# Audio-tower layer in float32: transposing normalised tokens whole and splitting them into high and low parts on the way out of PSUM

## The chip, the core and the metric

One NeuronCore of a Trainium2 chip runs the whole kernel. The metric is the device time of one execution in microseconds, the median over several runs.

## The reference

Input `x` is (128, 125, 192): 128 clips of 125 tokens with 192 features. Three stages follow.

```python
# tokens: keep the 87 highest scores of each clip, in order of score
xn = (x - mu) * rsqrt(var + eps) * gamma + beta
scores = einsum('bnd,d->bn', xn, w) + b
h = take(x, top_k(scores, 87))
# attention: 12 heads of 64, on the layer-normalised tokens
h = h + softmax(q k^T / 8) v @ w_out + b_out        # q, k, v = layernorm(h) @ w_qkv
# experts: one shared and three routed (two chosen per token), hidden width 384
n = layernorm(h)
h = h + silu(n @ gate) * (n @ up) @ down  [shared]  + the routed ones, weighted
```

Everything is float32. The kernel splits the operands of its projections: a value becomes a rounded high part (type float32r) and the rest, and a product is a sum of matmuls over the parts.

## The kernel before

**Tiling.** 32 groups of 4 clips each; a group has 4 x 87 = 348 kept tokens, held as 3 tiles of 116 tokens (partitions) by 192 features. A projection contracts over features, so it needs the tokens with features on the partitions: 192 features are 128 plus 64. The tile `xT` (and `yT` for the experts) is 128 x 4 x 348: slot 0 the high part of features 0 to 127, slot 3 their low part, slot 1 the high part of the last 64 features, twice (partitions 0 to 63 and 64 to 127), slot 2 their low part, twice. The weights are laid out to match (`w_hi`, `w_lo`, `w_rest`; list TERMS at L223), so that one projected block is five matmuls.

**How `xT` is made.** DVE normalises the tokens into `xn` (`normalise_tile`, L818). ACT copies `xn` rounded into `xs` columns 0 to 191 (`high_part_tokens` L590, `high_part_experts` L596; 576 elements per partition). POOL subtracts: `xn` minus the rounded value into columns 192 to 383 (`low_part`, L1097 and L1098). PE transposes three blocks of 128 columns of each of 3 tiles, nine transposes (`to_features`, L365), into three PSUM banks. ACT copies two of the banks out (`features`, L606), DVE the third, which holds the high parts in 64 partitions and the low parts in the other 64 and has to be written twice each: four copies of 64 x 348 (L826).

**Two such places per group.** The *x site* is `tokens_to_features(g + 1)` for the next group's attention; it stands in PE's order after the loop over head pairs and before the last eight down projections of the experts. The *y site* is `experts_to_features(g)`, inside `project(g + 1)` behind its block 12, for this group's experts. So there are 32 x sites (the first in the prologue) and 32 y sites (the last one on its own, in the tail).

**Order.** Each engine runs a sequence written out by hand, in program order, in a software pipeline over groups: step g does the attention of group g, the experts of group g - 1 and the projections of group g + 1. The semaphores are counters that each engine waits on. The first two steps and the last ones are written out, a loop over registers runs the others. In a step, seven rounds k = 0 to 6 interleave six pairs of heads (scores, row maximum on DVE L843, exponentials on ACT L624, transposed weights PE L435 and their copy ACT L631, PE L452) with twelve gate and up blocks (PE L475; DVE L859 and L865 finish one; ACT rounds it at L643; POOL takes the low part at L1165). PE may start gate/up block c only when DVE has finished block c - 2. ACT's high part of the next tokens stands at the head of round 5. After the rounds come the x site, eight of the twelve down projections (L493; each from the fifth on needs DVE's `combine` L887 of four before), the output projection (L509), and `project` for the next group (18 blocks, L403 and L406, with the y site and the first scores, L427, inside).

Of the kernel before, what the change touches and what calls it, by code (L numbers as in the profile page):

```python
# [5 lines left out]
ALU = mybir.AluOpType  # L6
# [45 lines left out]
def audio_tower_kernel(nc, x, gamma, beta, tok_w, tok_b, w_qkv, w_out, b_out, sh_gate, sh_up, sh_down,  # L52
# [49 lines left out]
    with ExitStack() as ctx:  # L102
        def sb(name, shape, dt=F32):
            return ctx.enter_context(nc.sbuf_tensor(name, shape, dt))

        def sem(name):
# [35 lines left out]
        acc = sb("acc", [TT, NT, 2 * D])  # L142
        xn = sb("xn", [TT, NT, D])
        xs = sb("xs", [TT, NT, 3 * 128], F32R)
        lst = sb("lst", [TT, NT, 6])
# [47 lines left out]
            f_sel f_row f_idx ld_h ld_v hbs  # L193
            x_bn x_aggr x_eps x_rstd x_norm x_hi x_lo
            y_bn y_aggr y_eps y_rstd y_norm y_hi y_lo
            xt_pe xev_a xev_d prj prj_a prj_d
# [143 lines left out]
        def _(pe):  # L340
# [21 lines left out]
            def to_features(banks, done):  # L362
                for k in range(3):
                    for t in range(NT):
                        last = mm(ps[:, banks[k], t * TT:(t + 1) * TT], xs[:, t, 128 * k:128 * (k + 1)].bitcast(F32),  # L365
                                  ident[0:TT, 0:TT], start=True, stop=True, is_transpose=True)
                    last.then_inc(done, 1)

            def tokens_to_features(g):
                wait(pe, S["x_hi"], g, 1, 1)  # L370
                wait(pe, S["x_lo"], g, 1, 1)
                wait(pe, S["sexp"], g, HU * UNITS, 0)
                wait(pe, S["pte"], g, UNITS, 0)
                to_features((0, 1, 2), S["xt_pe"])

            def project(g, rows, experts):
                wait(pe, S["xev_a"], g, 2, 2)
                wait(pe, S["xev_d"], g, 1, 1)
                for n in range(NPR):
# [36 lines left out]
            def scores(g, k):  # L416

                copied(pe, g, NV + 2 * k + 1)
                if k == 0:
                    wait(pe, S["yev_d"], g + -1, 1, 1)  # L420
                    wait(pe, S["yev_a"], g + -1, 2, 2)
                else:
                    wait(pe, S["sexp"], g, HU * UNITS, 2 * HU * k)
                for b in range(GB):
                    for odd in range(2):
                        rows, cols = slice(DH * odd, DH * (odd + 1)), slice(KEEP * b, KEEP * (b + 1))
                        last = mm(ps[0:KEEP, odd, cols], qk[rows, k, cols], qk[rows, OC + k, cols], start=True, stop=True)  # L427
                last.then_inc(S["s_pe"], 1)
# [27 lines left out]
            def gate_up(g, c, projected):  # L456
                if c == 0:
                    wait(pe, S["yev_a"], g, 2, 2)
                    wait(pe, S["yev_d"], g, 1, 1)
# [37 lines left out]
            def project_out(g, nxt):  # L497
                wait(pe, S["oev_a"], g, OC // 2, OC // 2)
                wait(pe, S["oev_d"], g, OC // 2, OC // 2)
                if nxt:  # L500
                    wait(pe, S["xev_a"], g + 1, 2, 1)
                else:
                    wait(pe, S["sexp"], g, HU * UNITS, HU * UNITS)
                if g.reg is None and g.off == 0:
                    pe.wait_ge(S["ld_small"], 16)
                for t in range(NT):
                    dst = ps[0:TT, 3, t * D:(t + 1) * D] if t < NT - 1 else ps[0:TT, 0, 0:D]
                    for c in range(OC):
                        last = mm(dst, oT[:, c, TT * t:TT * (t + 1)], w_o[:, c, :], start=(c == 0), stop=(c == OC - 1))  # L509
                    if t >= NT - 2:  # L510
                        last.then_inc(S["wo_pe"], 1)

            def experts_to_features(g):
                wait(pe, S["y_hi"], g, 1, 1)
                wait(pe, S["y_lo"], g, 1, 1)
                wait(pe, S["h2s"], g, 2, 2)
                to_features((0, 2, 1), S["yt_pe"])

# [48 lines left out]
        def _(act):  # L567
# [24 lines left out]
            def high_part_experts(g, nxt):  # L592
                wait(act, S["y_norm"], g, NT, NT)
                if nxt:
                    wait(act, S["xt_pe"], g + 1, 3, 3)
                af(xs[:, :, 0:D], xn[:, :, :], ACT.Copy).then_inc(S["y_hi"], 1)  # L596

# [6 lines left out]
            def features(dst, k, bk, src, g, done):  # L604
                wait(act, src, g, 3, 1 if k == 0 else 3)
                af(dst[:, k, :], bank(bk, 128, TOK), ACT.Copy).then_inc(done, 1)  # L606
# [47 lines left out]
            def step(g, ffn, nxt, nxt2, attn=True):  # L654
                for k in range(PH + 1):
                    if nxt and k == 5:
                        high_part_tokens(g + 1)
                    if attn and k >= 1:
# [20 lines left out]
                if nxt:  # L679
                    features(xT, 0, 0, S["xt_pe"], g + 1, S["xev_a"])  # L680
                    features(xT, 3, 2, S["xt_pe"], g + 1, S["xev_a"])
                if nxt2:
# [4 lines left out]
                if attn:  # L687
                    high_part_experts(g, nxt)
                if nxt:
                    for n in ACT_OUT[5:10]:  # L690
                        projected(g + 1, n)
                if attn:
                    features(yT, 0, 0, S["yt_pe"], g, S["yev_a"])
                    features(yT, 3, 1, S["yt_pe"], g, S["yev_a"])
                if nxt:
# [7 lines left out]
            for k in range(NPQ):  # L703
                split_weights(k)
            high_part_tokens(first)
            centre(first + 1)
            features(xT, 0, 0, S["xt_pe"], first, S["xev_a"])
            features(xT, 3, 2, S["xt_pe"], first, S["xev_a"])
            for n in ACT_OUT:
# [11 lines left out]
        def _(dve):  # L721
# [90 lines left out]
            def wait_to_normalise(g, k, other, split):  # L812
                wait(dve, S[k + "_rstd"], g, 1, 1)
                wait(dve, S[other + "_hi"], split, 1, 1)
                wait(dve, S[other + "_lo"], split, 1, 1)

            def normalise_tile(src, k, t):
                v.tensor_scalar(xn[:, t, :], src[:, t, :], lmv[:, t, 0:1], lrs[:, t:t + 1], ALU.subtract,  # L818
                                ALU.mult).then_inc(S[k + "_norm"], 1)
# [79 lines left out]
            def router_dots(g, t):  # L899
# [3 lines left out]
                for e in range(E):  # L903
                    n = t * E + e
                    wait(dve, S["rdot"], g, E * NT, n - 1)
                    v.tensor_tensor_reduce(out=rjunk[:, n % 2, :], in0=xn[:, t, :], in1=w_router[0:TT, e, :], scale=1.0,
                                           scalar=0.0, op0=ALU.mult, op1=ALU.add,
# [17 lines left out]
            def step(g, ffn, nxt, nxt2, attn=True):  # L925
# [39 lines left out]
                if nxt:  # L965
                    features(xT, 1, S["xt_pe"], g + 1, S["xev_d"])
                if ffn:
# [35 lines left out]
                if attn:  # L1003
                    features(yT, 2, S["yt_pe"], g, S["yev_d"])
                if nxt:
# [34 lines left out]
            score_stats(first + 1)  # L1040
            features(xT, 1, S["xt_pe"], first, S["xev_d"])
            score_dots(first + 1)
# [16 lines left out]
        def _(pool):  # L1059
# [28 lines left out]
            def ln_rstd(g, k):  # L1088
# [84 lines left out]
            def step(g, ffn, nxt, nxt2, attn=True):  # L1173
# [17 lines left out]
                else:  # L1191
                    for m in range(8, len(EP)):
                        split_low(m)
                if nxt:
                    low_part(g + 1, "x")
                if ffn:
# [7 lines left out]
                if nxt:  # L1204
                    residual_bias(g + 1)
                if attn:
                    low_part(g, "y")

# [4 lines left out]
            ln_rstd(first, "x")  # L1213
            low_part(first, "x")
            score_rstd(first + 1)
# [35 lines left out]
```

## Time and profile before

| | |
|---|---|
| runs, median of 3 | 2338.66 us (2338.63 to 2339.08) |
| the profiled execution: its time, its span | 2341.6 us, 2339.6 us |
| mean granted TensorE clock | 0.986 of 2.4 GHz |
| PE busy | 2217.9 us, 95% |
| DVE, ACT, POOL busy | 77%, 57%, 39% |
| one group's period in mid-run | 70.30 us |

The span is the time from the first to the last instruction. Engines: PE is TensorE (PEld its weight loads, which overlap matmuls), DVE is VectorE, ACT ScalarE, POOL GpSimd. Busy time is the time in which at least one instruction is under way. In a timeline a row merges instructions of one line; its count follows the x, and in square brackets stands the time for which the engine was idle before it and whom it waited for. Matmuls overlap, so the spacing of starts tells what a matmul costs in a stream, and its duration does not.

### The profile page before, as it was taken

How to read it: one execution, taken by the hardware profiler on the slowest of the kernel's cores; microseconds unless marked ns; L12 is line 12 of the kernel's file. 1: busy time of each engine (PE TensorE's matmuls, PEld its weight loads, DVE VectorE, ACT ScalarE, POOL GpSimd, SP SyncE). 2: the span in 40 equal slices, each digit the busy share in tenths (PEclk: the TensorE clock that was granted, in tenths of full speed). 3: DMA queues.
4: the chain of work that ended last, by engine and by line, in shares of the span. 5: the costliest groups of instructions: out<-in, count | busy, mean ns of one | idle time of the engine just before them, and what ended most of it. 6: DMA issues, size and time to landing. Idle time of an engine off the chain costs nothing.

```text
span 2339.6 us, 60251 instructions
## 1 busy us (share of the span) xinstructions
PE 2217.9 (95%) x18752; PEld 2096.4 (90%) x18752; DVE 1793.6 (77%) x5454; ACT 1342.4 (57%) x5147; POOL 902.6 (39%) x1317
## 2 busy tenths in 40 slices
PE   3699999999999999999999999999999999999997
PEld 3599999999999899999999999989999999999997
DVE  4477777877788777777877777877777877787765
ACT  2565555665555665555665555665555665555662
POOL 2443334343334343334343334343334343334333
PEclk9599999999999999999999999999999999999999
DMA  4211110011110011110011110011110011110000
GB/s 112 73 31 36 35 29 21 18 34 34 34 30 22 17 34 34 34 29 18 20 34 34 34 29 21 17 34 34 34 29 21 18 34 34 34 30 22 16 20 10
DMA packets 60804, 72.27 MB, mean 31 GB/s; under 512 B 14820, under 2 KB 46820, under 8 KB 60760
## 3 DMA queue, kind: packets, MB, share of 16 engines
q1 hardware_dynamic: 51544, 63.02, 9.9%
q0 software_dynamic: 9216, 8.69, 1.5%
q8 instruction: 24, 0.39, 0.1%
q14 instruction: 20, 0.16, 0.0%
HBM read 28.78 MB, written 8.55 MB: 16 GB/s over the span
## 4 chain that ended last, share of the span: by engine, by line
PE 56%; issue 13%; POOL 11%; DVE 9%; ACT 8%; DMA 1%; POOLq 0%; DVEq 0%; SPq 0%; ACTq 0%
PE ps L493 14%; PE ps L403 13%; PE ps L509 8%; PE ps L406 7%; ACT p L624 6%; PE ps L475 4%; POOL h L1107 4%; POOL h_lo L1165 3%; DVE nmx L843 3%; PE ps L365 3%; PE ps L452 2%; DVE xn L818 2%; PE ps L427 1%; PE ps L435 1%; ACT pT L631 1%
## 5 line engine op out<-in xcount | busy, mean ns | idle before, releaser
L1165 POOL TENSOR_TENSOR h_lo<-th,h_hi 128x348 fp32r<-128x348 f32 x384 | 365.9, 970 | 483.0 <-ACT h_hi L643 482.1
L624 ACT ACTIVATE p<-ps,nmx 87x87 f32<-87x87 f32 x1536 | 488.8, 337 | 36.6 <-DVE nmx L843 36.5
L475 PE MATMUL ps<-yT,w_hi 128*128 128x348 f32 x1536 | 494.7, 323 | 0.0
L475 PE MATMUL ps<-yT,w_rest 128*128 128x348 f32 x1536 | 370.0, 322 | 0.0
L493 PE MATMUL ps<-w_down,h_hi 128*116 128x384 f32 x1152 | 336.0, 345 | 0.0
L624 ACT ACTIVATION_READ_ACCUMULATOR p<-ps,nmx 87x1 f32 x1536 | 322.3, 210 | 0.0
L475 PE MATMUL ps<-yT,w_lo 128*128 128x348 f32 x768 | 278.8, 363 | 21.3 <-DVE th L865 16.5
L475 PEld LDWEIGHTS ps<-yT,w_hi 128*128 128x128 f32 x1536 | 291.3, 190 | 0.0
L1107 POOL DMA_INDIRECT h<-in_x_dram,idx x96 | 126.3, 1316 | 372.3 <-issue 330.1
L475 PEld LDWEIGHTS ps<-yT,w_rest 128*128 128x128 f32 x1536 | 269.1, 189 | 0.0
L493 PE MATMUL ps<-w_down,h_lo 128*116 128x256 f32 x1152 | 260.7, 280 | 0.0
L616 ACT ACTIVATE vt<-ps 116x384 f32<-116x384 f32 x160 | 78.8, 493 | 300.8 <-PE ps L406 300.8
L612 ACT ACTIVATE qk<-ps 128x348 f32<-128x348 f32 x288 | 133.0, 462 | 199.0 <-PE ps L403 199.0
L403 PE MATMUL ps<-xT,w_hi 128*128 128x348 f32 x768 | 245.1, 321 | 0.0
L435 PE MATMUL ps<-ident,p 87*87 87x87 f32 x1536 | 200.0, 253 | 40.5 <-ACT pT L631 40.5
L435 PEld LDWEIGHTS ps<-ident,p 87*87 87x87 f32 x1536 | 163.5, 159 | 67.8 <-issue 50.2
L631 ACT ACTIVATE pT<-ps 87x348 f32<-87x348 f32 x384 | 175.9, 458 | 79.7 <-PE ps L435 78.3
L851 DVE TENSOR_TENSOR p<-p,rsum 87x348 f32<-87x348 f32 x384 | 205.0, 534 | 13.2
L865 DVE SCALAR_TENSOR_TENSOR th<-th,ps 128x348 f32<-128x348 f32 x384 | 198.7, 518 | 14.1 <-PE ps L475 0.9
L493 PEld LDWEIGHTS ps<-w_down,h_lo 128*116 128x116 f32 x1152 | 204.1, 178 | 0.0
L859 DVE SCALAR_TENSOR_TENSOR th<-th,ps 128x348 f32<-128x348 f32 x384 | 193.0, 503 | 7.0 <-ACT th L638 7.0
L493 PEld LDWEIGHTS ps<-w_down,h_hi 128*116 128x116 f32 x1152 | 189.7, 178 | 5.5 <-DVE acc L887 5.3
(121 smaller groups left out, 4832.0 us busy)
## 6 DMA issues: line engine op xcount, KB each, us to landing
v<-vt SPq DMA_DIRECT2D x64, 240.0 KB
xt<-in_x_dram SPq DMA_DIRECT2D x32, 336.0 KB
v<-vt SPq DMA_DIRECT2D x64, 144.0 KB
out_dram<-acc SPq DMA_DIRECT2D x32, 252.0 KB
v<-vt SPq DMA_DIRECT2D x64, 48.0 KB
v<-vt SPq DMA_DIRECT2D x64, 39.0 KB
v<-vt SPq DMA_DIRECT2D x64, 30.0 KB
h<-in_x_dram,idx POOLq DMA_INDIRECT x96, 4.0
```

What stands on the lines that cost most here:

```text
L403: last = mm(dst, w[:, 128 * c:128 * (c + 1)], xT[:, xk, :], start=(k == 0), stop=(k == 4))
L435: last = mm(ps[0:KEEP, 2, b * KEEP:(b + 1) * KEEP], p[:, u % 2, b, :], ident[0:KEEP, 0:KEEP], start=True, stop=True, is_transpose=True)
L475: last = mm(dst, w[:, c0:c0 + 128], yT[:, xk, :], start=(k == 0), stop=(k == 4))
L493: last = mm(dst[:, 0:cols], hs[:, e * IC + c, TT * t:TT * (t + 1)], w_down[:, e, c, 0:cols], start=(k == 0), stop=(k == 5))
L509: last = mm(dst, oT[:, c, TT * t:TT * (t + 1)], w_o[:, c, :], start=(c == 0), stop=(c == OC - 1))
L624: af(p[:, u % 2, b, :], ps[0:KEEP, u % 2, b * KEEP:(b + 1) * KEEP], ACT.Exp, scale=-1.0, bias=nmx[:, u // 2 % 2, u % 2, b:b + 1], accum_ou ...
L631: af(pT[:, u % 2, :, :], bank(2, KEEP, HU * KEEP).rearrange("q (a n) -> q a n", a=HU), ACT.Copy).then_inc(S["pte"], 1)
L851: v.tensor_tensor(p[:, u % 2, :, :], p[:, u % 2, :, :], rsum[:, u % 4, :].unsqueeze(2).to_broadcast([KEEP, HU, KEEP]), ALU.mult).then_inc( ...
L859: v.scalar_tensor_tensor(out=t, in0=t, scalar=1.0, in1=bank(GU0 + 2 * (c % 2), 128, TOK), op0=ALU.add, op1=ALU.mult).then_inc(S["silus"], 1)
L865: v.scalar_tensor_tensor(out=th[:, c % 4, :], in0=th[:, c % 4, :], scalar=0.5, in1=bank(GU0 + 2 * (c % 2) + 1, 128, TOK), op0=ALU.mult, op ...
L1107: pool.indirect_dma_start(h[:, t, :], None, x.rearrange("b n d -> (b n) d"), bass.IndirectOffsetOnAxis(ap=idx[:, t:t + 1], axis=0)).then_i ...
L1165: q.tensor_tensor(h_lo[:, c, :], th[:, c % 4, :], h_hi[:, c, :].bitcast(F32), ALU.subtract).then_inc(S["h_los"], 1)
```

## The change

The rounding and the subtraction move behind the transposes. ACT no longer makes a high part of the tokens: it copies the last 64 columns of `xn` next to themselves (`rest_twice`, 192 elements per partition instead of 576), so that `xn` has two blocks of 128 columns. POOL's `low_part` is gone with its semaphores. PE transposes two blocks per tile, six transposes per site instead of nine, into two banks. ACT copies each bank out rounded (slots 0 and 1, the high parts), and DVE then subtracts that from the same bank (slots 3 and 2, the low parts): two operations of 128 x 348, each of which waits for ACT's copy. The output projection no longer waits for bank 0, which the x site doesn't use any more, and DVE's normalisation waits for the other site's transposes where it waited for its high and low parts.

```diff
-        xn = sb("xn", [TT, NT, D])
-        xs = sb("xs", [TT, NT, 3 * 128], F32R)
+        xn = sb("xn", [TT, NT, 2 * D1])
...
             def to_features(banks, done):
-                for k in range(3):
+                for half in range(2):
                     for t in range(NT):
-                        last = mm(ps[:, banks[k], t * TT:(t + 1) * TT], xs[:, t, 128 * k:128 * (k + 1)].bitcast(F32),
+
+                        last = mm(ps[:, banks[half], t * TT:(t + 1) * TT], xn[:, t, D1 * half:D1 * (half + 1)],
                                   ident[0:TT, 0:TT], start=True, stop=True, is_transpose=True)
                     last.then_inc(done, 1)
...
             def tokens_to_features(g):
-                wait(pe, S["x_hi"], g, 1, 1)
-                wait(pe, S["x_lo"], g, 1, 1)
+                wait(pe, S["x_twice"], g, 1, 1)
...
-                to_features((0, 1, 2), S["xt_pe"])
+                to_features((1, 2), S["xt_pe"])
...
                 if k == 0:
-                    wait(pe, S["yev_d"], g + -1, 1, 1)
-                    wait(pe, S["yev_a"], g + -1, 2, 2)
+                    wait(pe, S["yev_d"], g + -1, 2, 1)
...
-                if nxt:
-                    wait(pe, S["xev_a"], g + 1, 2, 1)
-                else:
-                    wait(pe, S["sexp"], g, HU * UNITS, HU * UNITS)
+                wait(pe, S["sexp"], g, HU * UNITS, HU * UNITS)
...
-                to_features((0, 2, 1), S["yt_pe"])
+                to_features((0, 2), S["yt_pe"])
...
-            def high_part_tokens(g):
-                wait(act, S["x_norm"], g, NT, NT)
-                wait(act, S["yt_pe"], g + -1, 3, 0)
-                af(xs[:, :, 0:D], xn[:, :, :], ACT.Copy).then_inc(S["x_hi"], 1)
...
+            def rest_twice(g, k):
+
+                wait(act, S[k + "_norm"], g, NT, NT)
+                af(xn[:, :, D:2 * D1], xn[:, :, D1:D], ACT.Copy).then_inc(S[k + "_twice"], 1)
...
-            def features(dst, bk, src, g, done):
-                wait(dve, src, g, 3, 2)
-
-                for part in range(2):
-                    for to in range(2):
-                        last = v.tensor_copy(dst[D2 * to:D2 * (to + 1), 1 + part, :],
-                                             ps[D2 * part:D2 * (part + 1), bk, 0:TOK])
-                last.then_inc(done, 1)
+            def features_low(dst, banks, highs, g, done):
+
+                for half in range(2):
+                    wait(dve, highs, g, 2, half + 1)
+                    v.tensor_tensor(dst[:, 3 - half, :], bank(banks[half], 128, TOK), dst[:, half, :].bitcast(F32),
+                                    ALU.subtract).then_inc(done, 1)
...
-            def low_part(g, k):
-
-                wait(pool, S[k + "_hi"], g, 1, 1)
-                q.tensor_tensor(xs[:, :, D:D + D2], xn[:, :, D1:D], xs[:, :, D1:D].bitcast(F32), ALU.subtract)
-                q.tensor_tensor(xs[:, :, 2 * 128:3 * 128], xn[:, :, 0:D1], xs[:, :, 0:D1].bitcast(F32),
-                                ALU.subtract).then_inc(S[k + "_lo"], 1)
```

On DVE the x site of a step stands between the last copy of attention outputs and the combines. Before, in the loop over steps (`xT<-ps` is the copy out of PSUM into slots 1 and 2, `acc` the experts' sum, L43 the helper that works out a wait):

```order
L871 COPY qk<-ps 128x348 [waits s_pv_pe]
L43 REGISTER_ALU
L826 CAST xT<-ps 64x348 [waits s_xt_pe]
L826 CAST xT<-ps 64x348 x3
L887 SCALAR_TENSOR_TENSOR acc<-ps,cw,acc 116x384 [waits s_comb,s_dn_pe] x3
```

In the changed kernel, the same place:

```order
L856 COPY qk<-ps 128x348 [waits s_pv_pe]
L43 REGISTER_ALU
L812 TENSOR_TENSOR xT<-ps,xT 128x348 [waits s_xev_a]
L43 REGISTER_ALU
L812 TENSOR_TENSOR xT<-ps,xT 128x348 [waits s_xev_a]
L872 SCALAR_TENSOR_TENSOR acc<-ps,cw,acc 116x384 [waits s_comb,s_dn_pe] x3
```

Four copies that wait for PE once have become two subtractions that wait for ACT, once each; nothing has changed places around them.

On PE, the y site inside `project`, before:

```order
L403 MATMUL ps<-xT,w_hi 128x348
L43 REGISTER_ALU
L365 MATMUL ps<-ident,xs 128x116 [waits s_h2s,s_y_lo,s_y_hi]
L365 MATMUL ps<-ident,xs 128x116 x8
L43 REGISTER_ALU
L403 MATMUL ps<-xT,w_lo 128x348 [waits s_prj_a]
```

And in the changed kernel:

```order
L402 MATMUL ps<-xT,w_hi 128x348
L43 REGISTER_ALU
L365 MATMUL ps<-ident,xn 128x116 [waits s_h2s,s_y_twice]
L365 MATMUL ps<-ident,xn 128x116 x5
L43 REGISTER_ALU
L402 MATMUL ps<-xT,w_lo 128x348 [waits s_prj_a]
```

The transposes have the same form as before (128 x 116), and six are left of nine.

## Rows read from the trace of the kernel before

**Rows 1.** Page, part 1: busy time, share of the span and instructions of each engine.
```profile
PE 2217.9 (95%) x18752; PEld 2096.4 (90%) x18752; DVE 1793.6 (77%) x5454; ACT 1342.4 (57%) x5147; POOL 902.6 (39%) x1317
```

**Rows 2.** Busy time in one group's period, mid-run; columns as printed above the row.
```profile
core 0: us, PE busy (x) PEld busy (x) DVE busy (x) ACT busy (x) POOL busy (x), PEclk, DMA share, GB/s
1048.20:1118.50 70.30, 68.94 (x597) 65.13 (x593) 55.90 (x173) 41.44 (x160) 27.50 (x40) 1.00 0.11 28
```

**Rows 3.** PE timeline, x site, then y site: start us, length, line, op.
```profile
1019.08 1.11 PE L365 MATMUL ps<-ident,xs 116*128 116x116 f32 x9
1019.95 0.41 PE L493 MATMUL ps<-w_down,h_hi 128*116 128x384 f32 x1
...
1044.34 1.06 PE L365 MATMUL ps<-ident,xs 116*128 116x116 f32 x9
1045.16 0.41 PE L403 MATMUL ps<-xT,w_lo 128*128 128x348 f32 x1
```

**Rows 4.** Chain that ended last, one group: start us, us, what.
```profile
1008.60 0.99 DVE xn L818
1009.59 0.79 DVE nmx L843
...
1010.84 0.53 DVE th L865
1011.41 1.87 PE ps L475 x10
...
1019.15 1.04 PE ps L365 x9
...
1047.79 0.78 PE ps L427 x16
```

**Rows 5.** Waits of PE and PEld, whole run: total us, times, longest.
```profile
PE ps L435 <- ACT pT L631: 40.5, 36, 6.8
...
PE ps L475 <- DVE th L865: 16.5, 31, 2.2
...
PEld ps L493 <- DVE acc L887: 5.3, 28, 0.2
```

**Rows 6.** Groups of instructions by line: count, busy us, mean ns, idle before.
```profile
L865 DVE SCALAR_TENSOR_TENSOR th<-th,ps 128x348 f32<-128x348 f32 x384 | 198.7, 518 | 14.1 <-PE ps L475 0.9
...
L606 ACT ACTIVATE xT<-ps 128x348 fp32r<-128x348 f32 x64 | 29.5, 461 | 73.0 <-PE ps L365 69.0
...
L590 ACT ACTIVATE xs<-xn 116x576 fp32r<-116x576 f32 x32 | 21.9, 683 | 60.1 <-DVE xn L818 60.1
...
L584 ACT ACTIVATE w_hi<-th 128x384 fp32r<-128x384 f32 x8 | 4.2, 530 | 5.8 <-DMA th<-n_L_ffn_routed_gate_dram 5.2 <-DMA th<-in_L_ffn_routed_up_dram 0.6
```

**Rows 7.** DVE timeline behind the x site of the same group.
```profile
1019.93 2.11 DVE L826 CAST xT<-ps 64x348 fp32r<-64x348 f32 x4 [0.21 <-PE ps L365]
...
1025.58 1.67 DVE L887 SCALAR_TENSOR_TENSOR acc<-ps,cw,acc 116x384 f32<-116x384 f32 x3
```

**Rows 8.** Weight-load timeline (PEld) at the last down projection.
```profile
1026.25 0.18 PEld L493 LDWEIGHTS ps<-w_down,h_hi 128*116 128x116 f32 x1 [0.19 <-DVE acc L887]
```

**Rows 9.** ACT and PE timelines at the fifth head pair, same group.
```profile
1009.63 0.68 ACT L590 ACTIVATE xs<-xn 116x576 fp32r<-116x576 f32 x1 [1.79 <-DVE xn L818]
...
1010.80 0.51 PE L435 MATMUL ps<-ident,p 87*87 87x87 f32 x4 [0.88 <-ACT pT L631]
```

**Rows 10.** Timeline of all engines, first step; then the tail (its POOL rows from the chain).
```profile
110.82 1.97 PE L365 MATMUL ps<-ident,xs 116*128 116x116 f32 x9 [1.39 <-issue]
...
2295.58 0.61 POOL xs L1097
2296.18 1.07 POOL xs L1098
...
2297.35 1.97 PE L365 MATMUL ps<-ident,xs 116*128 116x116 f32 x9 [6.56 <-POOL xs L1098]
...
2300.99 0.63 PE L475 MATMUL ps<-yT,w_lo 128*128 128x348 f32 x1 [1.67 <-issue]
```

More of the change, by code:

```diff
@@ L458, in gate_up @@
                     wait(pe, S["yev_a"], g, 2, 2)
-                    wait(pe, S["yev_d"], g, 1, 1)
+                    wait(pe, S["yev_d"], g, 2, 2)
                     if g.reg is None and g.off == 0:
@@ L513, in experts_to_features @@
             def experts_to_features(g):
-                wait(pe, S["y_hi"], g, 1, 1)
-                wait(pe, S["y_lo"], g, 1, 1)
+                wait(pe, S["y_twice"], g, 1, 1)
                 wait(pe, S["h2s"], g, 2, 2)
-                to_features((0, 2, 1), S["yt_pe"])
+                to_features((0, 2), S["yt_pe"])
             def step(g, ffn, nxt, nxt2, attn=True):
@@ L604, in features @@
             def features(dst, k, bk, src, g, done):
-                wait(act, src, g, 3, 1 if k == 0 else 3)
+                wait(act, src, g, 2, k + 1)
                 af(dst[:, k, :], bank(bk, 128, TOK), ACT.Copy).then_inc(done, 1)
@@ L687, in step @@
                 if attn:
-                    high_part_experts(g, nxt)
+                    rest_twice(g, "y")
                 if nxt:
@@ L704, in _ @@
                 split_weights(k)
-            high_part_tokens(first)
+            rest_twice(first, "x")
             centre(first + 1)
-            features(xT, 0, 0, S["xt_pe"], first, S["xev_a"])
-            features(xT, 3, 2, S["xt_pe"], first, S["xev_a"])
+            features(xT, 0, 1, S["xt_pe"], first, S["xev_a"])
+            features(xT, 1, 2, S["xt_pe"], first, S["xev_a"])
             for n in ACT_OUT:
@@ L813, in wait_to_normalise @@
                 wait(dve, S[k + "_rstd"], g, 1, 1)
-                wait(dve, S[other + "_hi"], split, 1, 1)
-                wait(dve, S[other + "_lo"], split, 1, 1)
+                wait(dve, S[other + "t_pe"], split, 2, 2)
             def normalise_tile(src, k, t):
-                v.tensor_scalar(xn[:, t, :], src[:, t, :], lmv[:, t, 0:1], lrs[:, t:t + 1], ALU.subtract,
+                v.tensor_scalar(xn[:, t, 0:D], src[:, t, :], lmv[:, t, 0:1], lrs[:, t:t + 1], ALU.subtract,
                                 ALU.mult).then_inc(S[k + "_norm"], 1)
-            def features(dst, bk, src, g, done):
-                wait(dve, src, g, 3, 2)
-                for part in range(2):
-                    for to in range(2):
-                        last = v.tensor_copy(dst[D2 * to:D2 * (to + 1), 1 + part, :],
-                                             ps[D2 * part:D2 * (part + 1), bk, 0:TOK])
-                last.then_inc(done, 1)
+            def features_low(dst, banks, highs, g, done):
[3 more added lines that the diff above has]
+                                    ALU.subtract).then_inc(done, 1)
             def projected(g, n):
@@ L905, in router_dots @@
                     wait(dve, S["rdot"], g, E * NT, n - 1)
-                    v.tensor_tensor_reduce(out=rjunk[:, n % 2, :], in0=xn[:, t, :], in1=w_router[0:TT, e, :], scale=1.0,
+                    v.tensor_tensor_reduce(out=rjunk[:, n % 2, :], in0=xn[:, t, 0:D], in1=w_router[0:TT, e, :], scale=1.0,
                                            scalar=0.0, op0=ALU.mult, op1=ALU.add,
@@ L1040, in _ @@
             score_stats(first + 1)
-            features(xT, 1, S["xt_pe"], first, S["xev_d"])
+            features_low(xT, (1, 2), S["xev_a"], first, S["xev_d"])
             score_dots(first + 1)
@@ L1213, in _ @@
             ln_rstd(first, "x")
-            low_part(first, "x")
             score_rstd(first + 1)
```

27 lines of the change are left out of this document (9 added, 18 removed).

## The prediction

> **What bounds the kernel now.** I read the page's busy shares first: PE is busy for 2217.9 us, 95% of the span, DVE for 1793.6 us [rows 1]. The windows of mid-run periods say that this is no mean over unlike stages: one group takes 70.30 us, PE is busy for 68.94 of them at a granted clock of 1.00, that is 2.4 GHz [rows 2]. So most of a period is a stream of matmuls, and the question is where it stops. The waits of PE name three places worth a look: the transposes of softmax weights wait for ACT's copy (L435, 40.5 us in all), the gate and up blocks for DVE (L475, 16.5 us in all), and the last down projection for DVE's combine (PEld L493, 5.3 us in 28 times) [rows 5]. The chain that ended last tells which of them count. In round 5 it runs from DVE's third normalised tile (0.99 us, L818) over the row maximum (L843) to L865 and then to PE L475 at 1011.41 [rows 4]. From there it stays on PE through the x site, the rest of the down projections, the output projection, `project` with the y site, and the first scores at 1047.79 [rows 4]. The reader is to see two stretches: from the last gate/up block of one group to the first rounds of the next PE is the path, and in the rounds DVE and ACT share it, starting from scores and selection that PE delivers. What PE saves in the first stretch moves all that follows.
>
> **Transposes.** Each site loses three of nine. At the x site nine occupy PE from 1019.08 to 1019.95, 0.87 us; at the y site from 1044.34 to 1045.16, 0.82 us [rows 3]. That is 1.69 / 18 = 0.094 us each, 0.28 us a site. Of the 64 sites three are priced below by themselves (the prologue's x site, the first step's, the tail's y site); 61 are left: 61 x 3 x 0.094 = **17.2 us**, on the path. The new six have the form of the old nine, plain float32 already before, so I price them alike. Bounds for one transpose: below, the smallest matmuls in a stream, 16 of L427 in 0.78 us, 0.049 us each; above, the chain's own 1.04 us for the nine, 0.116 us [rows 4]. That makes 9.0 to 21.2 us. I take the starts, because they are for this very instruction.
>
> The row shows 0.094 us between transposes of 116 columns [rows 3]. The Trainium skill ("TensorE: Matmul & The Clock Gate", section "Back-to-back issue gap") gives an isolated gap of N / 2.4 + 2.5 ns for a warm array, an estimate of 51 ns here, and says that pairs of weight load and matmul are spaced by both. By the 51 ns the transposes would give 9.3 us and the sum would be 2318.6 us.
>
> **The copies out of PSUM.** ACT has two copies of 0.461 us a site (L606) before and after [rows 6]. DVE has four of 64 x 348, 2.11 us in a row [rows 7]; they become two subtractions of 128 x 348 with one operand in PSUM and one in SBUF. The nearest row is L865, of the same size and kinds, 518 ns [rows 6]. They now hang on ACT: first bank transposed, copied (0.46), subtracted (0.52), the second pair overlapping by a copy. With 0.1 us for each handover, transposes that begin at 1019.08 have filled the first bank by about 1019.5, ACT's copies end at 1020.0 and 1020.5, the subtractions at 1020.6 and 1021.1, where the four copies ended at 1022.04 [rows 7]. DVE is thus 0.9 us earlier at its combines. The first that PE needs is the one before the last down projection; it came out of three that began at 1025.58 [rows 7], and PE's weight load idled 0.19 us for it [rows 8]. PE gets there only 0.28 us earlier than now, DVE up to 0.9 us: the wait goes. 28 x 0.19 = **5.3 us**. Bounds: nothing, and all of it. At the y site the DVE work shrinks in the same way; it stands beside PE's `project`, whose scores and blocks did not wait for it, and is worth nothing on the path there. If that cover were gone, the first scores would be late next.
>
> **ACT and POOL before the transposes.** ACT's rounding of 576 elements takes 683 ns; by the line through 384 elements at 530 ns [rows 6], 192 elements take 0.38 us, 0.31 less. At the x site this stands right ahead of the copy for which PE's L435 idles 0.88 us [rows 9], and that looks like 0.3 us per group. I give **nothing** for it: PE's next block waits for DVE's L865 anyway, which starts at 1010.84, takes 0.53 us and ends just before L475 starts at 1011.41 [rows 4]. An earlier L435 only lengthens the idle time behind it. POOL's two subtractions (0.61 and 1.07 us in the tail [rows 10]) end before PE asks for them in mid-run; nothing there either. No DMA is touched, and SP's queue holds the same issues; POOL's gather, its DMAs and its low parts of the experts only find their engine free a little sooner.
>
> **Waits that are added.** DVE's subtractions wait for ACT, with the combines queued behind them: priced above. The first scores wait for the first y subtraction instead of the four copies, and one subtraction behind one copy of ACT is done before four copies are. `xn` is now read by PE, so that the next normalisation waits for the other site's transposes, which are long done by then.
>
> **The ends.** In the tail nothing covers the y site. POOL's two operations run from 2295.58 to 2297.25, the transposes start at 2297.35 at half the clock, and the first gate block at 2300.99 [rows 10]. POOL's 1.7 us, ACT's 0.3 us, three transposes at 1.97 / 9 = 0.22 us, and a DVE step that is 1.06 us shorter make 3.7 us at most; but DVE first has its router products to finish (nine of them, ahead of its copies in the code), and that eats part of it. I take 2.3 us, between 1.06 and 3.7. In the first step the transposes at 110.82 wait 1.39 us for POOL and run at half the clock [rows 10]: 1.39 + 3 x 0.22 = 2.0 us, lower bound nothing. In the prologue the same parts lie in a row, but ACT's centring of the next tokens stands between: half of the tail's, 1.2 us, between nothing and 2.3. Together **5.5 us**.
>
> **Sum.** 17.2 + 5.3 + 5.5 = 28.0 us. The profiled execution took 2341.6 us with a span of 2339.6; the median of the runs is 2.9 us (0.13%) below it, so the sum is taken from the median: 2338.7 - 28.0 = **2310.7 us**. About 0.2% (4.7 us) is what a measurement of this kernel can tell from no change.
>
> **Rivals.**
>
> *The columns alone count* (chance 0.12). The transposes that go cost only what L427's small matmuls do, 0.049 us, because weight loads hide in the stream: 9.0 instead of 17.2 us, 2318.9 us. For it: PEld overlaps PE. Against: nine did take 0.85 us at both sites. The rule of the Trainium skill quoted above is on this rival's side.
>
> *ACT's shorter copy pays* (0.12). If what held L475 in round 5 was L435 and not DVE, 30 groups x 0.31 us = 9.3 us come on top: 2301.4 us. For it: 40.5 us of waits on L435 [rows 5]. Against: the chain goes over DVE.
>
> *PE only waits longer* (0.08). If the rounds are timed by something that PE's stretch does not move (POOL's gathers, say), L475 waits for L865 by as much more, and only the ends are left: 2338.7 - 5.5 = 2333.2 us, or no difference if these are smaller too. For it: DVE holds the chain in round 5. Against: its work in a group starts from PE's scores, which stand on the path [rows 4].
>
> *The chain from ACT to DVE takes the place of the wait* (0.04, slower). The place is the x site. Suppose that the pieces do not overlap and each is as slow as a related row: ACT 0.68 (L590 [rows 6]), DVE 0.99, as the stretched L818 [rows 4], 0.1 for a handover. The two subtractions end 3.5 us after the first bank, at about 1023.0, 1.0 us later than the four copies; the last down projection starts 1.0 us later than now, the y site gives back 0.3: 0.7 us lost per group, 30 groups, less the ends 5.5: 2355 us. It decides from about 0.5 us beyond 1022.04, so my 1021.1 would have to be 1.4 us short. Against: L865's 518 ns over 384 instances.
>
> That the change does not do what it says is ruled out: the order of PE's instructions holds six transposes a site.
>
> **How the numbers follow.** My forecast has 0.62, with its own range of 2305 to 2316 from the bounds of the last down projection's wait and of the ends; the rivals 0.12, 0.12, 0.08 and 0.04; 0.02 is left for what I do not see. The range reaches over the first two rivals, 2301 to 2321 us, and leaves out the others and some of the edges. Faster by over 0.2%: 0.62 + 0.12 + 0.12, 0.05 of the third rival, and 0.01, together 0.92; within 0.2%: 0.03 of the third, and 0.01: 0.04; slower: 0.04.
>
> **What would show it.** The period in mid-run is 0.75 us shorter, 69.55 us. L365 counts 384 and its six span some 0.56 us from the first to the next instruction's start. The two subtractions take 0.52 us each, and the second ends about 2 us after the x site's first transpose. PEld L493's wait for L887 is gone. PE's idle time before L435 shrinks by 0.3 us, while L475 still starts right behind L865. If the period is 70.3 again, the third rival is right; if PEld L493 waits longer, the fourth; if L475 starts earlier after the row maximum, the second.

## The result and the profile after

The changed kernel took **2314.85 us**, median of 4 runs (2313.99 to 2315.67), beside 2338.87 us (2338.63 to 2340.83, 4 runs) for the kernel before: a ratio of 0.9895, 95% interval 0.988 to 0.991, or 24.0 us less. The profiled execution took 2315.16 us. The forecast was 2310.7 us, in a range of 2301 to 2321.

The page, part 1, of the changed kernel:

```profile
span 2313.4 us, 59543 instructions
...
PE 2194.0 (95%) x18560; PEld 2075.0 (90%) x18560; DVE 1705.3 (74%) x5326; ACT 1322.1 (57%) x5147; POOL 797.3 (34%) x1189
```

PE has 192 instructions fewer, DVE 128 and POOL 128 [rows 1]. POOL lost 105 us of work and DVE 88, and the kernel gained 24. One period of mid-run, from one x site to the next, in the window view (columns: length, busy time of each engine, granted clock):

```profile
1038.50:1107.82 69.32, 67.96 (x582) 64.33 (x581) 52.94 (x167) 40.80 (x161) 24.17 (x37) 1.00 0.11 29
```

The PE timeline, x site, y site and the next x site:

```profile
1006.03 0.81 PE L365 MATMUL ps<-ident,xn 116*128 116x116 f32 x6
1006.61 0.41 PE L491 MATMUL ps<-w_down,h_hi 128*116 128x384 f32 x1
...
1030.82 0.76 PE L365 MATMUL ps<-ident,xn 116*128 116x116 f32 x6
1031.34 0.41 PE L402 MATMUL ps<-xT,w_lo 128*128 128x348 f32 x1
...
1075.35 0.81 PE L365 MATMUL ps<-ident,xn 116*128 116x116 f32 x6
```

The reader is to see start differences only, since the lengths are modelled. Six transposes hold PE for 0.58 us at x and 0.52 us at y, where nine held it for 0.87 and 0.82 [rows 3]. From x to y it is 24.79 us, before 25.26: 0.47 less, of which 0.29 are the x site's own. From x to the next x it is 69.32 us. In the kernel before, the x site behind that of [rows 3] is this one:

```profile
1089.04 1.11 PE L365 MATMUL ps<-ident,xs 116*128 116x116 f32 x9
```

From 1019.08 to 1089.04 it is 69.96 us. The period is **0.64 us shorter**, and the part from y to the next x gives only 0.17 of it, although the y site alone saves 0.30.

DVE behind the x site:

```profile
1007.07 0.95 DVE L812 TENSOR_TENSOR xT<-ps,xT 128x348 fp32r<-128x348 f32 x2 [0.41 <-ACT xT L594]
1007.94 1.31 DVE L872 SCALAR_TENSOR_TENSOR acc<-ps,cw,acc 116x384 f32<-116x384 f32 x2
...
1011.96 1.67 DVE L872 SCALAR_TENSOR_TENSOR acc<-ps,cw,acc 116x384 f32<-116x384 f32 x3
```

The two subtractions end at 1008.02, 1.99 us after the first transpose; the four copies ended 2.96 us after it [rows 3, 7]. PE's waits by line, in the changed kernel:

```profile
PE ps L433 <- ACT pT L619: 31.8, 36, 6.7
PE ps L473 <- DVE th L850: 29.8, 62, 2.3
```

PEld's wait on the combine, 5.3 us before [rows 5], is in the list no more. ACT's copy got shorter (L584, 360 ns), and 8.7 us of wait left L433 (L435 of before), but 13.3 us came to L473 (L475 of before) [rows 5]. One instance of it, round 5:

```profile
1066.76 0.51 PE L433 MATMUL ps<-ident,p 87*87 87x87 f32 x4 [0.55 <-ACT pT L619]
1067.69 0.43 PE L473 MATMUL ps<-yT,w_lo 128*128 128x348 f32 x1 [0.42 <-DVE th L850]
```

PE idles 0.55 us where it idled 0.88 [rows 9], and then 0.42 us one block later. The chain that ended last shows what holds that block:

```profile
1063.69 0.52 DVE xn L805 x2
...
1064.88 0.98 DVE xn L805
1065.87 0.79 DVE nmx L828
1066.66 0.43 DVE th L844
...
1067.12 0.53 DVE th L850
...
1067.69 1.86 PE ps L473 x10
```

The three normalised tiles of the next group start at 1063.69 and end at 1065.87; the row maximum and two steps of the gate follow, and then PE goes. ACT's copy of 0.36 us stands beside this chain, not in it.

### The profile page after: what moved, and what is told of

The parts are those of the page before. It is cut to its first block, busy times and chain, and to the rows that moved or that the text cites. A ratio compares the mean times of both kernels' runs of the same rounds, so it can differ in the third digit from the quotient of the medians.

```text
span 2313.4 us, 59543 instructions
## 1 busy us (share of the span) xinstructions
PE 2194.0 (95%) x18560; PEld 2075.0 (90%) x18560; DVE 1705.3 (74%) x5326; ACT 1322.1 (57%) x5147; POOL 797.3 (34%) x1189
## 4 chain that ended last, share of the span: by engine, by line
PE 55%; issue 13%; POOL 11%; DVE 10%; ACT 8%; DMA 2%; POOLq 0%; DVEq 0%; SPq 0%; ACTq 0%
PE ps L491 14%; PE ps L402 13%; PE ps L504 8%; PE ps L405 7%; ACT p L612 6%; PE ps L473 4%; POOL h L1085 4%; DVE nmx L828 3%; POOL h_lo L1143 3%; PE ps L450 2%; DVE xn L805 2%; PE ps L365 2%; PE ps L425 1%; PE ps L433 1%; ACT pT L619 1%
## 5 line engine op out<-in xcount | busy, mean ns | idle before, releaser
L473 PE MATMUL ps<-yT,w_hi 128*128 128x348 f32 x1536 | 494.3, 323 | 0.0
L473 PE MATMUL ps<-yT,w_rest 128*128 128x348 f32 x1536 | 369.2, 322 | 0.0
L491 PE MATMUL ps<-w_down,h_hi 128*116 128x384 f32 x1152 | 331.0, 343 | 0.0
L473 PE MATMUL ps<-yT,w_lo 128*128 128x348 f32 x768 | 278.8, 363 | 31.9 <-DVE th L850 29.8
L473 PEld LDWEIGHTS ps<-yT,w_hi 128*128 128x128 f32 x1536 | 291.3, 190 | 0.0
L473 PEld LDWEIGHTS ps<-yT,w_rest 128*128 128x128 f32 x1536 | 268.9, 189 | 0.0
L433 PE MATMUL ps<-ident,p 87*87 87x87 f32 x1536 | 200.0, 253 | 31.8 <-ACT pT L619 31.8
L433 PEld LDWEIGHTS ps<-ident,p 87*87 87x87 f32 x1536 | 163.5, 159 | 58.9 <-issue 41.5
L504 PE MATMUL ps<-w_o,qk 128*116 128x192 f32 x1152 | 193.3, 327 | 0.0
```

What stands on the lines that cost most here:

```text
L433: last = mm(ps[0:KEEP, 2, b * KEEP:(b + 1) * KEEP], p[:, u % 2, b, :], ident[0:KEEP, 0:KEEP], start=True, stop=True, is_transpose=True)
L473: last = mm(dst, w[:, c0:c0 + 128], yT[:, xk, :], start=(k == 0), stop=(k == 4))
L491: last = mm(dst[:, 0:cols], hs[:, e * IC + c, TT * t:TT * (t + 1)], w_down[:, e, c, 0:cols], start=(k == 0), stop=(k == 5))
```

## The experiments

Each is the changed kernel with one edit, unless said otherwise. "Period" is the median distance between POOL's totals of neighbouring groups (69.97 us before, 69.32 after). The kernel before was measured again beside the experiments, at 2338.5, 2339.6 and 2338.9 us (three sets of runs), so a difference between totals of two experiments is good to about 1 us; the ratios are each to the kernel before of the same set.

**Nine transposes again.** Are the transposes worth what their starts say?

```diff
-                for half in range(2):
+                for k, half in enumerate((0, 1, 1)):
...
-                    last.then_inc(done, 1)
+                    if k != 1:
+                        last.then_inc(done, 1)
```

> The changed kernel with three transposes more at each site: the second block of each tile is transposed twice into the same place, so nine instead of six; all else as changed. My theory: PE's stream is the path at both sites, and a transpose costs what the starts in the trace say, 0.094 us, 0.28 us a site: the mid-run period goes from 69.32 to about 69.9 us and the time up by 17 to 18 us. Rival (the columns alone count, 0.049 us each): up by 9 to 10 us. Rival (PE only waits longer in the rounds): no change.

Measured: 2332.52 us (2331.63 to 2335.74), ratio to the kernel before 0.9973 (0.9962 to 0.9983); period 69.90 us. This is 17.7 us more than the changed kernel, 0.58 us a period, 0.097 us for each of six transposes. From x to y it is 25.09 us, 0.30 more than in the changed kernel: only the x site's own transposes came back there. Hence the count of transposes is worth 17.7 of the 24.0 us, and neither "the columns alone count" (0.049 each) nor "PE only waits longer" (nothing) can stand.

**A longer copy on ACT.** A second copy of 192 elements ahead of the real one at the x site.

```diff
+                if k == "x":
+                    af(xn_more[:, :, :], xn[:, :, D1:D], ACT.Copy)
                 af(xn[:, :, D:2 * D1], xn[:, :, D1:D], ACT.Copy).then_inc(S[k + "_twice"], 1)
```

> The changed kernel with a second copy of the last 64 columns on ACT (192 elements, into a tile nobody reads) ahead of the one at the x site, so that ACT is held there about as long as by the old rounding. My theory: PE's L435 (here L433) waits 0.3 us longer for the copy of the transposed weights, and the gate/up block behind it starts as before, since it waits for DVE: period 69.3 us, time within 1 us. Rival (ACT's shorter copy pays): period up by 0.25 to 0.3 us, time up by 8 to 9 us.

Measured: 2313.91 us (2311.2 to 2315.76), 0.9892 (0.9877 to 0.9907); period 69.31. No change beside the changed kernel: ACT's time there is covered by DVE's chain, as forecast, and "ACT's shorter copy pays" falls.

**A longer stretch on DVE.** Two more subtractions between the two of the x site.

```diff
+                    if dst is xT and half == 1:
+                        for more in range(2):
+                            v.tensor_tensor(xT_more[:, more, :], bank(banks[half], 128, TOK), dst[:, half, :].bitcast(F32),
+                                            ALU.subtract)
```

> The changed kernel with two subtractions more on DVE at the x site (128 x 348 each, into a tile nobody reads), which makes DVE's work there about as long as the four copies were. My theory: the last down projection waits for DVE's combine again, some 0.1 to 0.2 us a period, 3 to 6 us in all. Rival (that wait was already covered by something else): no change.

Measured: 2318.12 us (2317.13 to 2322.67), 0.9916 (0.9903 to 0.993); period 69.40. DVE came to its combines 0.9 us later, about as late as before the change, and the period rose by 0.08 us. In that kernel a gap on DVE, told of below, is 0.13 us shorter as well (0.24 instead of 0.37 us), which the edit was not meant to do. That gap lies between y and x; from x to y, where the late DVE acts, it is 25.00 us against 24.79, 0.21 more, and the wait before the last down projection is back:

```profile
PEld ps L492 <- DVE acc L877: 7.0, 28, 0.3
```

This reading rests on the trace; the total alone says only 3.3 us slower.

**POOL's two subtractions back**, with nobody waiting for their result.

```diff
+                q.tensor_tensor(xs_more[:, :, D:D + D2], xn[:, :, D1:D], xn[:, :, 0:D2], ALU.subtract)
+                q.tensor_tensor(xs_more[:, :, 0:D1], xn[:, :, 0:D1], xn[:, :, D1:2 * D1],
+                                ALU.subtract).then_inc(S["more"], 1)
```

> The changed kernel with POOL's two subtractions back at both sites (same sizes, into a tile nobody reads); PE does not wait for them. My theory: they are off the path in mid-run, only DVE's router products at the y site get slower again (mean of L906 back from 353 to about 440 ns); period 69.3 us, time within 1.5 us (part of the ends comes back). Rival (POOL's load in mid-run was worth something): period up by 0.1 us or more, time up by over 3 us.

Measured: 2316.81 us (2314.14 to 2317.49), 0.9907 (0.9892 to 0.9922); period 69.27. As work beside other work in mid-run the 105 us of POOL were worth nothing. The total lies 2.0 us above that of the changed kernel, 0.5 more than forecast, and the ranges overlap; DVE's router products became slower than forecast (mean 485 ns, 353 in the changed kernel, 440 before), and the period did not feel it. This says nothing of waiting for them, which the changed kernel no longer does.

**Six tiny instructions in the prologue.** After the sums above, 0.13 us a period was missing between y and x. The timelines of DVE in round 4 hold it. Kernel before, then changed:

```profile
1072.24 0.32 DVE L805 BATCH_NORM_AGGREGATE lmv<-lst 116x2 f32<-116x6 f32 x3 [0.15 <-DVE lst L800]
1072.48 0.88 DVE L843 TENSOR_REDUCE nmx<-ps 87x8 f32<-87x696 f32 x1
```

```profile
1058.43 0.31 DVE L793 BATCH_NORM_AGGREGATE lmv<-lst 116x2 f32<-116x6 f32 x3 [0.15 <-DVE lst L788]
1058.80 0.88 DVE L828 TENSOR_REDUCE nmx<-ps 87x8 f32<-87x696 f32 x1
```

From moments to row maximum it is 0.24 us before and 0.37 after, with the same two instructions and, by the order of DVE's instructions, nothing new between them. What differs is where they lie in DVE's program: the change took instructions away ahead of them. So the edit adds six memsets outside the loop and nothing in it.

```diff
+            for n in range(6):
+                v.memset(spot[:, n:n + 1], 0.0)
             features_low(xT, (1, 2), S["xev_a"], first, S["xev_d"])
```

> The changed kernel with six memsets of one element more on DVE in the prologue, before the loop; nothing in the loop is changed. In the changed kernel's loop the row maximum of round 4 starts 0.37 us after the moments of the layer norm began, 0.24 us in the kernel before, with the same instructions and waits ahead of it. My theory: this 0.13 us hangs on where the loop's instructions lie, and not on what they wait for; in the run with longer DVE work at the x site, which put six instructions more ahead of the loop's end, it was 0.24 us again. Then the period goes from 69.32 to about 69.2 us and the time down by 3 to 4 us. Rival (it comes from a wait that the change moved): period 69.32 us, no difference.

Measured: 2313.91 us (2310.68 to 2315.82), 0.9883 (0.9868 to 0.9898); period 69.21; the gap is 0.24 us again (1059.99, 1060.23). The total can't be told from the changed kernel's; the period fell by 0.11 us with not one instruction of the loop altered. The 3 to 4 us forecast for the total did not show: its two irregular periods (more on them below) are 3.2 and 3.3 us longer than the rest in the profiled execution, in the changed kernel's 1.7 and 1.6. The gap itself is steady in every trace. It is 0.37 us in the four experiments that leave DVE's program as the change has it (nine transposes, ACT, POOL, and the short low parts below) and 0.24 us in the four that add instructions to it or take one away; where the tiles only move (the late normalisation below) it stays at 0.37. So the 0.13 us hang on where the instructions lie, as far as these runs tell, and not on what the change computes. By which mechanism was not tried.

**The wait of the x normalisation dropped.** The change lets PE read `xn` itself, so the next normalisation waits for the other site's transposes. I had costed that at nothing.

```diff
-                wait(dve, S[other + "t_pe"], split, 2, 2)
+                if k == "y":
+                    wait(dve, S[other + "t_pe"], split, 2, 2)
```

> The changed kernel without the wait of the tokens' normalisation for the y site's transposes, which DVE's own subtractions have already seen. It takes one register instruction of DVE out of the loop. Theory (place of the instructions): the normalisation itself gains nothing, and the 0.37 us in round 4 may move or not; time within 4 us. Rival (the wait itself costs): the normalised tiles start earlier behind the weights' scaling, by 0.1 us or more, and the period shrinks by that.

Measured: 2292.09 us (2290.01 to 2295.26), 0.9794 (0.9781 to 0.9807); period 68.59. Neither expectation has this: it is far beyond 4 us, and the first tile starts no earlier behind the instruction ahead of it. The transposes waited for lie far back (1030.82, the normalisation 1063.69), yet 22.8 us went. Of the 0.73 us a period, 0.13 is the gap above (0.24 here too), and 0.60 lies in the three tiles. The tile view of round 4 (min, median, max ns), changed kernel, then this one:

```profile
L805 DVE TENSOR_SCALAR xn<-h,lmv,lrs x3: 370/979/985, 1063.7 to 1064.9; 116x192 f32<-116x192 f32 x3
```

```profile
L806 DVE TENSOR_SCALAR xn<-h,lmv,lrs x3: 369/370/992, 1054.5 to 1055.1; 116x192 f32<-116x192 f32 x3
```

Two tiles of three are stretched from 0.37 to 0.98 us in the changed kernel, one here. Beside them runs POOL, in the changed kernel first:

```profile
1063.82 1.94 POOL L1143 TENSOR_TENSOR h_lo<-th,h_hi 128x348 fp32r<-128x348 f32 x2 [2.34 <-ACT h_hi L631]
```

```profile
1054.61 2.24 POOL L1144 TENSOR_TENSOR h_lo<-th,h_hi 128x348 fp32r<-128x348 f32 x2 [2.22 <-ACT h_hi L631]
```

The second tile, in the changed kernel, starts at 1063.98, after POOL's first operation (1063.82 to 1064.85), and ends 0.12 us after it. In the other kernel, where a register instruction for the dropped wait no longer stands ahead of the tiles, the two start at the same distance (POOL at 1054.61, the second tile at 1054.77), but the tile keeps its 0.37 us and POOL's two operations take 0.3 us longer instead. The kernel before has the same 2.18 us for three tiles there, so this is a reserve of both kernels and no cost of the change.

**The tiles without POOL beside them.** Is POOL what stretches them, and are they the path? The low parts of hidden chunks 7 and 8 are made for 4 columns only; the rest of these two low parts is left out of the experts' second product.

```diff
+                n = 4 if c in (7, 8) else TOK
...
-                q.tensor_tensor(h_lo[:, c, :], th[:, c % 4, :], h_hi[:, c, :].bitcast(F32),
+                q.tensor_tensor(h_lo[:, c, 0:n], th[:, c % 4, 0:n], h_hi[:, c, 0:n].bitcast(F32),
```

> The changed kernel, with POOL's low parts of the hidden chunks 7 and 8 made for 4 of their columns only (the others stay zero, so this part of the experts' second product is left out). These two subtractions (1.94 us for both) lie beside round 4's three x normalisations, which take 2.18 us there and 1.07 us at the y site, where POOL is idle. Theory A: POOL's subtractions stretch the tiles, and the tiles, through ACT's copy behind them, set when PE goes on in round 5: the three tiles take about 1.1 us, and the period falls from 69.32 by 0.6 to 1.1 us, so 2280 to 2296. Theory B: the stretch is DVE's own (a wait or the reads of its instructions): the three tiles still take about 2.2 us and the time stays within 3 us of the changed kernel's 2314.9. Theory C: the tiles get shorter, but another chain (POOL's reciprocal root, or the rest of the low parts) takes their place: tiles 1.1 us, period down by less than 0.2, about 2309 to 2314.

Measured: 2276.7 us (2275.92 to 2279.94), 0.9739 (0.9725 to 0.9752); period 68.08, 1.24 less.

```profile
1046.52 0.95 DVE L805 TENSOR_SCALAR xn<-h,lmv,lrs 116x192 f32<-116x192 f32 x3
```

The three tiles take 0.95 us, 1.23 less, and all of it comes out in the period. The expectation had 1.1 us for the tiles and at most that for the period; both came out better, so the time lies 3.3 us below its band. Theory A holds: in round 4 POOL's operations hold DVE's tiles, and these hold PE. The Trainium skill ("SBUF — State Buffer", section "SBUF: two separate sides") describes the pair of ports that DVE and GpSimd share as an exclusive lock, held for a whole instruction. The rows agree in this: each of round 4's tiles takes 0.37 us or 0.98 and nothing between, and of the second tile and POOL's first operation one loses: the tile 0.61 us in the changed kernel, POOL's operation 0.30 us (1.33 instead of 1.03) in the run without the wait. They do not show how long the pair is held, since the stretched tile ends only 0.12 us after POOL's operation.

**The normalisation moved to round 6**, the last round before the transposes; ACT's copy goes behind that round's first copy of softmax weights.

```diff
-                    if nxt and k == 4:
+                    if nxt and k == 6:
                         wait_to_normalise(g + 1, "x", "y", g + -1)
...
-                    if nxt and k == 5:
-                        rest_twice(g + 1, "x")
                     if attn and k >= 1:
                         copy_pT(g, 2 * k - 2)
+                    if nxt and k == 6:
+                        rest_twice(g + 1, "x")
```

> The changed kernel with the normalisation of the next tokens moved from the end of round 4 to round 6 on DVE (behind the last gate/up block), and ACT's copy of the last 64 columns with it, behind the first copy of transposed weights of round 6. If my reading of round 5 is right (the path goes over DVE's normalisation and row maximum to L865, which PE's L475 waits for), PE's stall there of about 1.3 us a period goes, DVE takes the 1.1 us of normalisation in a place where it waits for PE anyway: period 68.0 to 68.5 us, time 2275 to 2290 us. Rival (the rounds are held by ACT or POOL as well): PE waits elsewhere in the rounds and the period stays above 69.0 us. If x_twice comes too late, PE waits at the x site instead.

Measured: 2274.17 us (2271.89 to 2274.43), 0.9715 (0.9701 to 0.9728); period 67.93, a little better than the forecast (2275 to 2290 us, 68.0 to 68.5). Nothing is left out here. The tiles still take long, but nobody waits: ACT's copy behind them ends at 1055.02, and the first transpose starts at 1056.45.

```profile
1052.53 2.10 DVE L805 TENSOR_SCALAR xn<-h,lmv,lrs 116x192 f32<-116x192 f32 x3
```

PE's waits there fell from 31.8 to 14.8 us (L433) and from 29.8 to 17.1 us (L473):

```profile
PE ps L473 <- DVE th L850: 17.1, 32, 2.2
PE ps L433 <- ACT pT L619: 14.8, 6, 6.7
```

**The same move in the kernel before.** The same edit, with ACT's rounding step (`high_part_tokens`) in place of its copy.

```diff
-                    if nxt and k == 4:
+                    if nxt and k == 6:
...
-                    if nxt and k == 5:
-                        high_part_tokens(g + 1)
                     if attn and k >= 1:
                         copy_pT(g, 2 * k - 2)
+                    if nxt and k == 6:
+                        high_part_tokens(g + 1)
```

> The kernel before with the same move (normalisation to round 6 on DVE, ACT's rounding behind the first copy of round 6). Here POOL's two subtractions, 1.7 us, stand between ACT's rounding and the transposes of the x site. Theory: the stall of round 5 goes here too, but the x site now waits for POOL, so that the gain is smaller than in the changed kernel: period 69.0 to 69.6 us against 69.97. Rival (POOL's subtractions are never in the way): as large a gain as in the changed kernel, 68.7 us or less.

Measured: 2322.98 us (2320.51 to 2326.51), 0.9931 (0.9918 to 0.9945); period 69.37. It gains 17 us there against 41 in the changed kernel, mainly since the transposes come to wait for POOL's subtractions (in the kernel before 26.9 us in 2 waits, both in the ends):

```profile
PE ps L365 <- POOL xs L1098: 46.0, 30, 20.3
...
1077.58 1.09 PE L365 MATMUL ps<-ident,xs 116*128 116x116 f32 x9 [0.68 <-POOL xs L1098]
```

So the change is worth 24.0 us where the normalisation is early and 48.8 us (2322.98 less 2274.17) where it is late: the shorter way from tiles to transposes pays only once something asks for it.

**Both, the late normalisation without the wait.**

```diff
-                    if nxt and k == 4:
+                    if nxt and k == 6:
...
-                wait(dve, S[other + "t_pe"], split, 2, 2)
+                if k == "y":
+                    wait(dve, S[other + "t_pe"], split, 2, 2)
```

> The changed kernel with both: the x normalisation in round 6 instead of round 4, and without the wait on the y site's transposes, which lie more than four rounds back. If what the dropped wait gave (0.73 us a period) came through round 5's normalisation being on the path, nothing is left for it to give once the normalisation is off it: within 3 us of the late one's 2274.2. If it was a gain of the instructions themselves wherever they stand, it adds up: 2250 to 2256. Between the two, should only the 0.12 us in round 4's gap come back: about 2270.

Measured: 2268.03 us (2267.72 to 2269.84), 0.9697 (0.9684 to 0.971); period 67.75. The dropped wait gives about 6 us now instead of 22.8: 0.18 us a period, 0.13 of it the gap in round 4 (0.37 us in the late kernel, 0.24 here), 0.05 unexplained. This is the best version, 3.0% below the kernel before.

## Why the prediction was right, and where it missed

- **Transposes**, 17.2 us forecast. By the starts 0.29 and 0.30 us a site, 61 x 0.295 = 18.0 us; putting them back cost 17.7. Right. The trace and the experiment both say about 0.1 us for each. The 51 ns that I set against it, an estimate of 9.3 us for all, come from the isolated gap of the Trainium skill ("TensorE: Matmul & The Clock Gate", section "Back-to-back issue gap"). That section says of this formula that it gives too little for small matmuls, because it leaves out the weight load. So it was no support for the rival *The columns alone count*, though I put it on that side; the trace agrees with the section, as each of these transposes has a weight load and they start 0.09 to 0.10 us apart and not 0.05.
- **The last down projection's wait**, 5.3 us. x to y fell by 0.47, 0.18 beside the transposes: 28 x 0.18 = 5.0 us. The experiment with a longer stretch on DVE brings this wait back. Right, and DVE's end 1.99 us behind the first transpose was forecast as 2.
- **ACT's shorter copy, POOL's work**, nothing. Right: doubling the one and restoring the other changed nothing that stands clear of the scatter. The 0.3 us that L433 waits less turned up behind it at L473.
- **The ends**, 5.5 us. No experiment tests this term; it is read from the two traces. The first step's y site is 3.8 us earlier (131.75 before, 127.98 after; forecast 3.2). In the tail, from the last output projection's sum (L881 on DVE) to the gate block it is 2.4 us less, as forecast (2.3), but the end won only 1.6. Together 5.4: the sum is right by luck, since one part came out 0.6 us above the forecast and the other 0.7 us below. In the tail this takes 0.8 us back:

```profile
2278.48 0.49 PE L473 MATMUL ps<-yT,w_lo 128*128 128x348 f32 x1
2278.77 0.49 PE L473 MATMUL ps<-yT,w_hi 128*128 128x348 f32 x1
2279.06 0.60 PE L473 MATMUL ps<-yT,w_rest 128*128 128x348 f32 x2
2279.50 0.32 PE L473 MATMUL ps<-yT,w_hi 128*128 128x348 f32 x1
```

```profile
2274.00:2278.50 4.50, 4.50 (x16) 4.50 (x17) 1.25 (x3) 0.46 (x1) 0.00 (x0) 0.50 0.00 0
2280.00:2284.00 4.00, 4.00 (x26) 4.00 (x26) 2.51 (x5) 1.81 (x5) 1.40 (x2) 1.00 0.00 0
```

The first fence is PE's timeline, the second the windows of the same stretch. The gate blocks run at a granted clock of 0.50, the lower level of 1.2 GHz, until 2279.50, 5.5 us from their start at 2273.99. In the kernel before they did so for 4.0 us, from 2300.99 to 2304.98. 1.5 us more at half speed is 0.75 us lost.

- **The step that failed** is "What PE saves in the first stretch moves all that follows". It does, but the rounds between did not stay as they were: round 4's gap of 0.13 us came in, 30 x 0.13 = 3.9 us. The forecast had no term for a change of position.
- **A number misread**: the forecast, and the table of times ahead of it, took the length of a window, 70.30 us, for the period. The period before was 69.97 us, so its "69.55" should have read 69.22; measured was 69.32.

The sum by measured terms: 18.0 + 5.0 + 5.4 - 3.9 = 24.5 us, against 24.0 of the medians. The 0.5 us left is within what two irregular periods in every run make: near the 9th and the 20th period each trace shows one that is 1.4 to 3.4 us longer, of varying size (3.1 and 1.5 us in the kernel before, 1.7 and 1.6 in the changed one). The profiled executions differ by 26.4 us, because that of before was 2.7 above its median.

The slower rival, ACT then DVE in place of the wait, did not come: its place was right, for the experiment with two more subtractions loses there, but the real operations took 0.46 and 0.52 us, as their nearest rows said, and not the prices of stretched ones.

## What to carry to other kernels

Price an edit at the place where it stands, by the starts of the same instructions in the trace, and then ask of the waits that remain what ends right behind them: here 105 us less work on POOL gave nothing, and 192 transposes of 0.1 us fewer on PE gave 17.7. Read the mean duration of a group by single instances as well: one tile at 0.37 us and two at 0.98 was the largest reserve in sight, it stood on the chain of both kernels, and moving these tiles gave more than the change itself. A change that shortens a way nobody waits for is worth measuring again after the schedule has been pulled tight against it.

## What the hardware showed that I had not expected

- DVE's tiles (float32, SBUF to SBUF, a scalar pair as operands) take 0.37 us alone and in round 4 0.98 us beside POOL's subtraction, unless that gives way: then it takes 1.33 us instead of 1.03, and the tile keeps its 0.37.
- Dropping a wait on a semaphore that is long there was worth 0.73 us a period: 0.13 of it in the gap of round 4, and 0.60 because one tile less was stretched. Why dropping it does that is not settled: the distance from the first tile's start to POOL's is 0.13 us in both traces, and to the second tile's 0.29.
- 0.13 us a period seem to hang on where DVE's instructions lie. Six memsets ahead of the loop took them away; dropping a wait did too, and so did two more subtractions.
